# Sending the maxima earlier and moving weight rounding to ScalarE in a gated cross-attention block

## The chip, the cores and the metric

The kernel runs on one core of one Trainium2 chip. The metric is the time of one execution on the device in microseconds (us), the median of several runs. One more execution was taken with the hardware profiler; the rows below are from that one. In them PE is TensorE's matmuls, PEld its weight loads, DVE VectorE, ACT ScalarE, POOL GpSimd and SPq the queue of SyncE, which only sends transfers here.

## The reference

Eight images (NB = 8) of 100 queries (LQ) with 256 features look at 361 keys (LK) each, with 16 heads of 16 features, and then pass a feed-forward layer with ternary weights.

```python
x = x + tanh(g_xattn[0]) * xattn(layernorm(x), ctx)      # 16 heads
x = x + tanh(g_ffn[0]) * ffn(layernorm(x))
# xattn
q, k, v = query @ wq.T + bq, value @ wk.T + bk, value @ wv.T + bv
ctx = softmax(q @ k.T / 4) @ v;  return ctx @ dense.T + bd
# ffn: bitlinear twice, with gelu between
xq = act_quant(rmsnorm(x))           # rounds x * 127/max|x|
wq = clip(round(w / mean|w|), -1, 1) * mean|w|
h = gelu(xq @ w1q.T + b1);  return bitlinear(h, w2, b2)
```

## The kernel before

The work is a pipeline of ten steps, n = -2 to 7, written out by hand for every engine. In step b the attention of image b runs, while the raw scores and maxima of image b + 1, the projections of image b + 2 (one key half of b + 3 among them), the up projection of image b - 1 and the down projection of image b - 2 run beside it. Steps 1 to 6 are built alike ("grouped": units of scores in pairs); steps -2 to 0 fill the pipeline, step 7 and a tail drain it. Each engine has a queue in program order; semaphores tie the queues together, and a wait stops everything behind it on its engine.

Queries and keys are split into three bf16 parts (`part0`, `residue`, `part1`, `residue`), and SP sends the parts into the stacks `stk_q` and `stk_k` (`stack`, L426 and L431), from which scores are made. Scores are made twice: `scores_q` (L1460, queries by keys, `ps_s`, three banks) only for the row maxima, which DVE takes (`maxes`, L981), and `scores_k` (L1518, keys by queries, `ps_t`) for the exponentials on ACT (`exps`, L729), which `mix` (L1539) multiplies with the values. The negated maxima go into the second scores as two more rows: DVE makes `nm` in two bf16 parts (`minus_max`, L986 and L987), PE transposes it (`mT`, L1499), DVE copies it out (`mT_evict`, L1013), and SP sends it into `stk_q` (`maxima`, L437). The next step's first `scores_k` waits for that transfer. A step is cut into twelve units u (`UNITS`); numbers such as `K_AT`, `Q1T_AT`, `KN_AT` say at which unit another image's work stands in the queue, and `HEADS_BY` how many heads of raw scores are made by then.

At the end of a step PE makes the last mixes, the transposition of nm, the last values (L1424), the turned attention result (`rawT`, L1547, behind ACT's copy `raw`, L875), the down projection (`down_mm`, L1601, into bank 0 of `ps_s`) and `cnT` (L1555); the next step opens with two units of `scores_k`, `dense` (L1564) and two raw scores.

POOL adds biases to the residual stream (`x1_bias` L589 and `x_bias` L583) as the last things of its step. The weights of the feed-forward layer are made ternary once: magnitudes on ACT (`magnitudes`, L764) and their sum on PE (`weight_sum`, L1494), the scale on DVE (`weight_scale`), rounding on POOL (`ternary` stage 0), bounding on DVE (`bounded`, L1210) and the shift back to whole numbers on POOL (`ternary` stage 1). w1's run from step 0 to step 1, w2's from step 1 to step 2. `fill` (L1722) makes matmuls whose result nobody reads; before the change it stands in the tail only.

Of the kernel before, what the change touches and what calls it, by code (L numbers as in the profile page):

```python
# [23 lines left out]
ALU = mybir.AluOpType  # L24
# [3 lines left out]
NB, LQ, D = 8, 100, 256  # L28
# [43 lines left out]
def build(nc, x, ctxT, wT, w1T, w2T, cols, rows, out):  # L72
    ctx = ExitStack()
    with ctx:
# [74 lines left out]
        rounded = (wt, wjunk)  # L149
# [141 lines left out]
        LATER = 2  # L291
# [11 lines left out]
        class Step:  # L303
            def __init__(self, n, base):
# [5 lines left out]
                self.grouped = 0 < n < NB - 1  # L310
                self.up = 0 <= n - 1 < NB
# [29 lines left out]
        FILL = (8, 4, 6)  # L341

# [35 lines left out]
        def _(sp):  # L378
# [60 lines left out]
            def step(st):  # L439
# [10 lines left out]
                if b == 0:  # L450
                    sp.dma_start(w2_sb[:, :, :], w2T).then_inc(s_w2, 16)
# [10 lines left out]
                if b == 0:  # L462
                    sp.dma_start(row_sb[:, R1:R1 + F], rows[R1:R1 + F].partition_broadcast(P)).then_inc(s_b1, 16)
# [15 lines left out]
        def _(gp):  # L479
# [123 lines left out]
            def step(st):  # L603
# [1205 lines left out]
```

## Time and profile before

| what | value |
|---|---|
| median of 3 runs | 218.05 us (216.15 to 218.1) |
| the profiled execution's own time | 215.69 us |
| span of its instructions | 213.9 us |
| mean granted clock of TensorE | 0.933 of 2.4 GHz |
| busy share PE, DVE, ACT, POOL | 85%, 76%, 62%, 34% |
| starts of steps 1 to 7 (first scores_k) | 48.71, 73.42, 95.50, 115.62, 135.74, 154.83, 173.21 us |

The time holds the span and 1.8 us around it. The start of a step is the start of its first `scores_k` on PE; the stretches of the rows below are cut there. A granted clock of 1.00 is 2.4 GHz, 0.50 is 1.2 GHz.

### The profile page before, as it was taken

To read this page: it belongs to the slowest core of one execution; us is meant where nothing else is said; L and a number is where in the kernel's file an instruction comes from. 1 tells how busy PE (TensorE), PEld (TensorE's weight loads), DVE (VectorE), ACT (ScalarE), POOL (GpSimd) and SP (SyncE) were. 2 spreads that over 40 slices of the span, in tenths; PEclk is the share of its full clock that TensorE was granted. 3 is DMA by queue.
4 is the path that set the end of the run, shared out by engine and by line. 5 is a ranking of instruction groups with operands and counts; after the bars stand their busy time and mean duration, and the time that the engine had idled before them with its cause. 6 is when DMAs were issued, how large, how long until landed. Compare 5 with 4: busy or idle time off the path is not lost.

```text
span 213.9 us, 5027 instructions
## 1 busy us (share of the span) xinstructions
PE 181.7 (85%) x1855; PEld 120.8 (57%) x1855; DVE 161.9 (76%) x492; ACT 132.4 (62%) x246; POOL 72.9 (34%) x88
## 2 busy tenths in 40 slices
PE   8799998858997698889989998999878969974792
PEld 8456645346773475567757765685655545451251
DVE  3763696945589889989898989889799875238882
ACT  2226635951558676597789778867974695580620
POOL 7051542392059205730480076009403201400310
PEclk9999999995899999999999999999999996589558
DMA  5655999965042504133432244105500000000001
GB/s 156 232 157 146 226 199 311 344 188 168 3 131 83 142 3 129 53 107 88 121 107 77 74 135 133 42 0 144 142 22 2 3 22 3 0 0 0 19 0 41
DMA packets 19268, 21.12 MB, mean 99 GB/s; under 512 B 2388, under 2 KB 17172, under 8 KB 18988
## 3 DMA queue, kind: packets, MB, share of 16 engines
q1 hardware_dynamic: 18786, 20.60, 33.9%
q8 instruction: 15, 0.25, 0.5%
q10 hardware_dynamic: 458, 0.20, 0.4%
q14 instruction: 9, 0.07, 0.1%
HBM read 7.84 MB, written 0.82 MB: 40 GB/s over the span
## 4 chain that ended last, share of the span: by engine, by line
PE 42%; DVE 26%; issue 12%; DMA 9%; SPq 4%; ACT 3%; POOL 2%; DVEq 0%; POOLq 0%; ACTq 0%
DVE mx L981 10%; PE ps_m L1401 7%; PE ps_s L1460 6%; PE ps_t L1518 5%; PE ps_o L1539 5%; DMA stk_q<-nmT 5%; PE ps_m L1432 3%; PE ps_m L1413 3%; DVE hb L1123 3%; PE ps_m L1564 3%; DMA w_sb<-wT 3%; DVE nm L986 2%; DMA stk_q<-parts 2%; SPq L426 2%; DVE wjunk L1210 1%
## 5 line engine op out<-in xcount | busy, mean ns | idle before, releaser
L729 ACT ACTIVATE pr<-ps_t 128x400 f32<-128x400 f32 (+1 forms) x96 | 44.1, 503 | 28.9 <-PE ps_t L1518 28.7
L981 DVE TENSOR_REDUCE mx<-ps_s 100x1 f32<-100x361 f32 x112 | 54.9, 525 | 8.8 <-PE ps_s L1460 8.1
L1460 PE MATMUL ps_s<-stk_k,stk_q 96*128 96x361 bf16 x112 | 30.5, 325 | 5.8 <-DVE mx L981 3.9
L595 POOL TENSOR_SCALAR xq<-xc,fq 100x256 f32<-100x256 f32 x7 | 3.4, 480 | 82.3 <-DVE fq L1114 82.3
L1539 PE MATMUL ps_o<-pr,va 128*32 128x100 f32 (+1 forms) x768 | 30.4, 266 | 1.1 <-ACT pr L729 1.1
L1518 PE MATMUL ps_t<-stk_q,stk_k 98*128 98x100 bf16 x384 | 28.4, 215 | 2.8 <-DMA stk_q<-nmT 2.0
L1518 PEld LDWEIGHTS ps_t<-stk_q,stk_k 98*128 98x128 bf16 x384 | 22.5, 101 | 11.5 <-DMA stk_q<-nmT 3.4
L1401 PE MATMUL ps_m<-ctx_sb,w_sb 128*128 128x361 f32 x64 | 23.5, 492 | 0.8 <-DMA ctx_sb<-ctxT 0.8
L1539 PEld LDWEIGHTS ps_o<-pr,va 128*32 128x32 f32 (+1 forms) x768 | 16.1, 112 | 9.3 <-issue 3.8
L1460 PEld LDWEIGHTS ps_s<-stk_k,stk_q 96*128 96x128 bf16 x112 | 10.0, 100 | 18.7 <-DVE mx L981 14.5
L664 ACT ACTIVATE kqf<-ps_m,col_sb 128x361 f32<-128x361 f32 x16 | 9.0, 562 | 18.2 <-PE ps_m L1401 18.2
L1432 PE MATMUL ps_m<-w_sb,ctx_sb 128*128 128x256 f32 (+1 forms) x60 | 15.6, 382 | 0.0
L1401 PEld LDWEIGHTS ps_m<-ctx_sb,w_sb 128*128 128x128 f32 x64 | 12.0, 199 | 5.8 <-issue 1.7
L1123 DVE SCALAR_TENSOR_TENSOR hb<-ps_m,dq,row_sb 100x512 f32<-100x512 f32 x14 | 10.4, 742 | 6.0 <-PE ps_m L1583 6.0
L564 POOL TENSOR_TENSOR res<-kqf,parts 128x978 f32<-128x978 f32 x6 | 11.9, 1979 | 5.3 <-ACT parts L695 5.3
L567 POOL TENSOR_TENSOR parts<-res,parts 128x978 bf16<-128x978 f32 x6 | 11.6, 1940 | 3.8 <-ACT parts L700 3.8
L995 DVE TENSOR_REDUCE mx<-ps_s 100x1 f32<-100x361 f32 x16 | 7.9, 527 | 6.2 <-PE ps_s L1477 4.6
L1432 PEld LDWEIGHTS ps_m<-w_sb,ctx_sb 128*128 128x128 f32 (+1 forms) x60 | 10.4, 182 | 1.8
L1564 PE MATMUL ps_m<-w_sb,cnT 128*100 128x256 f32 x32 | 9.5, 425 | 0.9 <-DVE cnT L1270 0.9
L1583 PE MATMUL ps_m<-w1q,q1T 128*128 128x512 bf16 x28 | 9.2, 412 | 0.3 <-ACT q1T L768 0.3
L1413 PE MATMUL ps_m<-xnT,w_sb 128*128 128x100 f32 x60 | 8.5, 283 | 0.3 <-ACT xnT L675 0.3
L1102 DVE TENSOR_REDUCE big<-hg 100x1 f32<-100x1024 f32 x7 | 8.5, 1210 | 0.0
(205 smaller groups left out, 348.0 us busy)
## 6 DMA issues: line engine op xcount, KB each, us to landing
stk_k<-parts SPq DMA_DIRECT2D x42, 180.5 KB, 2.8
stk_q<-parts SPq DMA_DIRECT2D x46, 64.0 KB, 2.4
ctx_sb<-ctxT SPq DMA_DIRECT2D x8, 361.0 KB, 4.5
stk_k<-parts SPq DMA_DIRECT2D x12, 90.2 KB, 2.2
w_sb<-wT SPq DMA_DIRECT2D x4, 256.0 KB, 5.2
w_sb<-w1T SPq DMA_DIRECT2D x1, 1024.0 KB, 7.1
w_sb<-w2T SPq DMA_DIRECT2D x1, 1024.0 KB, 11.6
out<-yo SPq DMA_DIRECT2D x8, 100.0 KB
```

Source lines behind the costliest of these rows:

```text
L564: nc.gpsimd.tensor_tensor(res[:, :], kqf[:, b % 2], parts[:, 0], ALU.subtract).then_inc(r1_done, 1)
L567: nc.gpsimd.tensor_tensor(parts[:, 2], res[:, :], parts[:, 1], ALU.subtract).then_inc(p2_done, 1)
L729: nc.scalar.activation(pr[0:KEYS[c], u % EXPS, :], ps_t[0:KEYS[c], u % 2, 0:G * LQ], ACT.Exp, scale=SCALE).then_inc(exp_done, 1)
L981: V.reduce_max(mx[:, s:s + 1], ps_s[0:LQ, s % 3, 0:LK], AX_X).then_inc(s_read, 1)
L1123: V.scalar_tensor_tensor(out=hb[:, at_], in0=ps[0:LQ, :], scalar=dq[:, 0:1], in1=b1[0:LQ, at_], op0=ALU.mult, op1=ALU.add).then_inc(free[s ...
L1401: last = MM(ps[:, 0:LK], w_sb[:, 1, c, half * P:(half + 1) * P], ctx_sb[:, b % RING, c, :], start=(c == 0), stop=(c == CH - 1))
L1413: last = MM(to[:, half * LQ:(half + 1) * LQ], w_sb[:, 0, c, half * P:(half + 1) * P], xnT[:, c, :], start=(c == 0), stop=(c == CH - 1))
L1432: last = MM(ps[0:KEYS[k], at_:at_ + D], ctx_sb[:, b % RING, c, KOFF[k]:KOFF[k] + KEYS[k]], w_sb[:, 2, c, :], start=(c == 0), stop=(c == CH ...
L1460: MM(ps_s[:, s % 3, 0:LK], stk_q[0:TR, b % RING, s, :], stk_k[0:TR, b % RING, s, :], start=True, stop=True).then_inc(s_full, 1)
L1518: last = MM(ps_t[:, u % 2, j * LQ:(j + 1) * LQ], stk_k[:, b % RING, s, KOFF[c]:KOFF[c] + P], stk_q[:, b % RING, s, 0:LQ], start=True, stop ...
L1539: last = MM(ps_o[32 * j:32 * j + 32, g * LQ:(g + 1) * LQ], va[0:KEYS[c], b % 2, c, s, :], pr[0:KEYS[c], u % EXPS, j * LQ:(j + 1) * LQ], st ...
L1564: last = MM(ps[0:LQ, 0:D], cnT[:, c, :], w_sb[:, 3, c, :], start=(c == 0), stop=(c == CH - 1))
```

## The change

- SP sends w2's load in step 0 behind the maxima of image 1 (it stood ahead of image 2's stacks).
- POOL waits for `nm_ready` ahead of `x1_bias` and `x_bias` in steps 0 to 6.
- On DVE `mT_evict` follows `minus_max` at once; the second hidden half, the last values and `norm` come behind it, `norm` behind `normalize`.
- On PE the last pair of `scores_k` of a grouped step (units 10 and 11) stands ahead of the raw scores of unit 10. The first two raw scores of an image are made at the end of the step before (steps 1 to 5), ahead of the next step's `scores_k` and `dense`. The down projection goes to bank 2.
- The second key half of image 3 (`Kx`) is made at the end of step 0 instead of in step 1, on PE and ACT.
- w1: ACT shifts it back, in halves at units 3 and 7 of step 1 (`ternary_w1`). w2: ACT takes its magnitudes at units 4 and 5 of step 1 (they stood ahead of the step) and rounds it in halves, at unit 9 of step 1 and unit 3 of step 2 (`round_w2`); POOL keeps the rounding of w1 and the shift of w2.
- Step 7 gets five fill matmuls behind its first `dense`.

```diff
@@ Step @@
+                self.ahead_of = 2 if 1 < n < NB - 1 else 0
@@ SyncE, step @@
-                if b == 0:
-                    sp.dma_start(w2_sb[:, :, :], w2T).then_inc(s_w2, 16)
                 if st.kqv:
                     stack(b + 2, 0)
...
                 if st.maxs and b >= 0:
                     maxima(b + 1, st)
                 if b == 0:
+                    sp.dma_start(w2_sb[:, :, :], w2T).then_inc(s_w2, 16)
@@ GpSimd, step @@
                 if st.up:
                     up(b - 1)
-                if b == 1:
-                    ternary(0, 1)
                 if st.kqv:
                     residue(b + 2, 1)
-                if b == 1:
-                    ternary(1, 0)
                 if st.down:
                     down(b - 2)
                 if b == 2:
-                    ternary(1, 1)
+                    ternary_w2()
                 if st.kqv:
                     residue(b + 2, 2)
+                if st.maxs:
+                    gp.wait_ge(nm_ready, b + 1)
                 if st.up:
                     x1_bias(b - 1)
@@ ScalarE @@
+            def ternary_w1(half):
+                act.wait_ge(w1_bounded, 1)
+                at_ = slice(half * F, (half + 1) * F)
+                nc.scalar.activation(w1q[:, :, :].rearrange("p c f -> p (c f)")[:, at_], wt[:, at_], ACT.Copy, bias=-ROUND
+                                     ).then_inc(w1_ready, 1)
+            def round_w2(half):
+                act.wait_ge(w_scaled, 2)
+                at_ = slice(half * F, (half + 1) * F)
+                nc.scalar.activation(wjunk[:, at_], w2_sb[:, :, :].rearrange("p c f -> p (c f)")[:, at_], ACT.Copy,
+                                     scale=wscale[:, 1:2], bias=ROUND).then_inc(w2_rounded, 1)
                 if b == 1:
-                    magnitudes(1, 0)
-                    magnitudes(1, 1)
+                    k_evict(3, STEPS[2], "Kx")
...
+                    if b == 1 and u in (3, 7):
+                        ternary_w1((u - 3) // 4)
+                    if b == 1 and u in (4, 5):
+                        magnitudes(1, u - 4)
+                    if (b, u) in ((1, 9), (2, 3)):
+                        round_w2(b - 1)
@@ VectorE, step @@
                 if st.maxs:
                     minus_max(b + 1)
+                if st.maxs:
+                    mT_evict(b + 1, st)
                 if st.up:
                     hidden(st, 1)
                 if st.maxs:
+                    values(b + 1, st, "V2")
+                if b == 0:
+                    weight_scale(0, st)
+                if st.attn:
+                    normalize(b, st)
                     if st.ahead:
                         norm(b + 3)
-                    if b == 0:
-                        weight_scale(0, st)
-                    mT_evict(b + 1, st)
-                    values(b + 1, st, "V2")
-                if st.attn:
-                    normalize(b, st)
@@ TensorE @@
             def down_mm(st):
                 pe.wait_ge(s_read, NH * min(st.n + 2, NB))
-                bank = 1 if st.n == NB - 1 else 0
+                pe.wait_ge(nm_moved, min(st.n + 1, NB - 1))
+                bank = 1 if st.n == NB - 1 else 2
+            def pair_of(b, u, st):
+                scores_k(b, u)
+                scores_k(b, u + 1)
+                if u % MIXES == 0:
+                    for before in range(max(u - MIXES, 0), u):
+                        mix(b, before, st)
@@ TensorE, step @@
                         dense(b - 1, step_before(st))
-                        if b == 1:
-                            weight_sum(1, st)
+                        if b == NB - 1:
+                            pe.wait_ge(y_ready, NB - 3)
+                            fill(LAST_FILL)
...
+                        if st.grouped and u == LAST_PAIR:
+                            pair_of(b, u, st)
                         if u > K_AT:
                             scores_q(b + 1, st.heads_by(u), st.heads_by(u + 1))
...
+                    if b == 1 and u == KN_AT:
+                        weight_sum(1, st)
...
                 if st.attn:
                     cnT_(b, st)
+                if b + 1 < NB:
+                    scores_q(b + 2, 0, STEPS[b + 3].ahead_of)
```

TensorE at units 9 to 11 of step 3 before the change (L1583 up projection, L1460 raw scores, L1518 scores_k, L1539 mixes, L1591 the turned input of the down projection).

```order
L1583 MATMUL ps_m<-w1q,q1T 128x512 x2
L1460 MATMUL ps_s<-stk_k,stk_q 128x361 x3
L1583 MATMUL ps_m<-w1q,q1T 128x512 x2
L1518 MATMUL ps_t<-stk_q,stk_k 128x100 x8
L1539 MATMUL ps_o<-pr,va 32x100 x8
L1591 MATMUL ps_m<-identb,q 128x100 x8
```

The same units of the changed kernel, whose lines are shifted (L1611 up, L1546 scores_k, L1567 mixes, L1488 raw scores).

```order
L1611 MATMUL ps_m<-w1q,q1T 128x512 x2
L1546 MATMUL ps_t<-stk_q,stk_k 128x100 x8
L1567 MATMUL ps_o<-pr,va 32x100 x8
L1488 MATMUL ps_s<-stk_k,stk_q 128x361 x3
L1611 MATMUL ps_m<-w1q,q1T 128x512 x2
L1619 MATMUL ps_m<-identb,q 128x100 x8
```

The last pair of scores_k went, with a pair of mixes, ahead of three raw scores and of the second half of the up projection.

TensorE over the border of steps 3 and 4 before the change (L1555 cnT, L1564 dense, L1401 keys, L1390 xT).

```order
L1555 MATMUL ps_m<-ident,cn 128x100 x2
L1518 MATMUL ps_t<-stk_q,stk_k 128x100 x8
L1564 MATMUL ps_m<-w_sb,cnT 100x256 x2
L1460 MATMUL ps_s<-stk_k,stk_q 128x361 x2
L1401 MATMUL ps_m<-ctx_sb,w_sb 128x361 x2
L1390 MATMUL ps_m<-ident,xn 128x100 x2
```

The same border in the changed kernel (L1583 cnT, L1592 dense, L1430 keys, L1419 xT).

```order
L1583 MATMUL ps_m<-ident,cn 128x100 x2
L1488 MATMUL ps_s<-stk_k,stk_q 128x361 x2
L1546 MATMUL ps_t<-stk_q,stk_k 128x100 x8
L1592 MATMUL ps_m<-w_sb,cnT 100x256 x2
L1430 MATMUL ps_m<-ctx_sb,w_sb 128x361 x2
L1419 MATMUL ps_m<-ident,xn 128x100 x2
```

Two raw scores of the next image came from behind dense to ahead of the step's first scores_k.

ScalarE from step 0's last copy (L875) to part 0 (L695) in step 1, before the change (L764 magnitudes, L729 exponentials, L664 a key half, L675 the turned input, L669 and L670 queries).

```order
L875 ACTIVATE raw<-ps_o 128x400
L764 ACTIVATE wjunk,wsum<-w_sb 128x1024 x2
L729 ACTIVATE pr<-ps_t 128x400
L729 ACTIVATE pr<-ps_t 105x400
L664 ACTIVATE kqf<-ps_m,col_sb 128x361
L675 ACTIVATE xnT<-ps_m 128x200
L729 ACTIVATE pr<-ps_t 128x400 x2
L669 ACTIVATE kqf<-ps_m,col_sb 128x100
L670 ACTIVATE kqf<-ps_m,col_sb 128x100
L729 ACTIVATE pr<-ps_t 105x400
L729 ACTIVATE pr<-ps_t 128x400
L695 ACTIVATE parts<-kqf 128x978
```

The changed kernel in step 1 from the second pair of exponentials on (L732 exponentials, L773 `ternary_w1`, L698 part 0, L767 magnitudes, L666 a key half).

```order
L732 ACTIVATE pr<-ps_t 128x400 x2
L671 ACTIVATE kqf<-ps_m,col_sb 128x100
L672 ACTIVATE kqf<-ps_m,col_sb 128x100
L773 ACTIVATE w1q<-wt 128x1024
L732 ACTIVATE pr<-ps_t 105x400
L732 ACTIVATE pr<-ps_t 128x400
L698 ACTIVATE parts<-kqf 128x978
L767 ACTIVATE wjunk,wsum<-w_sb 128x1024 x2
L732 ACTIVATE pr<-ps_t 128x400
L732 ACTIVATE pr<-ps_t 105x400
L666 ACTIVATE kqf<-ps_m,col_sb 128x361
L773 ACTIVATE w1q<-wt 128x1024
```

The magnitudes moved in between the third and the fourth pair of exponentials, and passes over half of w1 stand behind the queries and behind the key half; one over half of w2 follows behind part 1.

VectorE at the end of step 4 before the change (L986, L987 nm; L1123 hidden half; L975 norm; L1013 nmT; L1021 values; L1048, L1058 normalize).

```order
L986 TENSOR_SCALAR nm<-mx 100x16
L987 SCALAR_TENSOR_TENSOR nm<-mx,nm 100x16
L1123 SCALAR_TENSOR_TENSOR hb<-ps_m,dq,row_sb 100x512
L975 TENSOR_SCALAR xn<-x_sb,mv,rstd 100x256
L1013 COPY nmT<-ps_s 32x100
L1021 TENSOR_TENSOR va<-ps_s,row_sb 128x16x16
```

The same place of the changed kernel.

```order
L1008 TENSOR_SCALAR nm<-mx 100x16
L1009 SCALAR_TENSOR_TENSOR nm<-mx,nm 100x16
L1035 COPY nmT<-ps_s 32x100
L1145 SCALAR_TENSOR_TENSOR hb<-ps_m,dq,row_sb 100x512
L1043 TENSOR_TENSOR va<-ps_s,row_sb 128x16x16
L1070 RECIPROCAL rden<-ps_m 100x16
L1080 TENSOR_TENSOR cn<-ps_m,rden 100x256
L997 TENSOR_SCALAR xn<-x_sb,mv,rstd 100x256
```

nmT's copy went from the fifth place to the third, and norm behind the normalized result.

## Rows read from the trace of the kernel before

**Rows 1.** Windows by step: stretch, length, busy us, granted clock, DMA share, GB/s.
```profile
48.71:73.42 24.71, 21.33 (x211) 14.80 (x212) 18.32 (x51) 13.36 (x25) 10.79 (x9) 0.87 0.35 99
...
73.42:95.50 22.08, 19.30 (x223) 13.47 (x223) 20.23 (x54) 15.65 (x29) 9.49 (x8) 1.00 0.30 85
...
115.62:135.74 20.12, 18.97 (x224) 13.50 (x224) 17.56 (x52) 15.95 (x30) 7.19 (x7) 1.00 0.36 101
...
173.21:189.00 15.79, 13.60 (x164) 7.31 (x162) 7.27 (x26) 10.30 (x19) 3.30 (x5) 0.68 0.03 8
```

**Rows 2.** Waits: waiting line, releaser: us in total, times, longest.
```profile
PE ps_s L1499 <- DVE nm L987: 5.5, 5, 2.2
```

**Rows 3.** Timeline, end of step 4: start, us, engine, line; idle before in brackets.
```profile
130.19 0.90 ACT L729 ACTIVATE pr<-ps_t 105x400 f32<-105x400 f32 x2 [1.03 <-PE ps_t L1518]
...
131.11 0.73 POOL L589 TENSOR_TENSOR xb<-x,b2g 100x256 f32<-100x256 f32 x1
...
131.17 0.70 DVE L986 TENSOR_SCALAR nm<-mx 100x16 bf16<-100x16 f32 x1
...
131.91 0.65 DVE L987 SCALAR_TENSOR_TENSOR nm<-mx,nm 100x16 bf16<-100x16 f32 x1
...
132.35 0.60 SPq L431 DMA_DIRECT2D stk_q<-parts  x1
...
132.61 0.22 PE L1499 MATMUL ps_s<-identb,nm 100*32 100x100 bf16 x1 [0.85 <-DVE nm L987]
...
133.67 0.66 SPq L437 DMA_DIRECT2D stk_q<-nmT  x1
...
135.22 0.36 PE L1555 MATMUL ps_m<-ident,cn 100*128 100x100 f32 x2
```

**Rows 4.** Timeline, end of step 0, DVE.
```profile
42.69 0.18 DVE L987 SCALAR_TENSOR_TENSOR nm<-mx,nm 100x16 bf16<-100x16 f32 x1
```

**Rows 5.** Transfers of line 431, over the whole program.
```profile
DMA to landing us min/median/max: 2.0/2.5/4.8
```

**Rows 6.** Timeline, end of step 1, POOL and DVE.
```profile
67.67 1.91 POOL L567 TENSOR_TENSOR parts<-res,parts 128x978 bf16<-128x978 f32 x1
...
67.75 1.86 DVE L986 TENSOR_SCALAR nm<-mx 100x16 bf16<-100x16 f32 x1
```

**Rows 7.** Timeline, ACT: a magnitude, a key half, part 0 in step 4.
```profile
43.92 1.06 ACT L764 ACTIVATE wjunk<-w_sb 128x1024 f32<-128x1024 f32 x1
...
55.07 0.56 ACT L664 ACTIVATE kqf<-ps_m,col_sb 128x361 f32<-128x361 f32 x1 [4.91 <-PE ps_m L1401]
...
122.19 1.02 ACT L695 ACTIVATE parts<-kqf 128x978 bf16<-128x978 f32 x1
```

**Rows 8.** DMA issues: KB each, median us from issue to landing.
```profile
w_sb<-w1T SPq DMA_DIRECT2D x1, 1024.0 KB, 7.1
...
w_sb<-w2T SPq DMA_DIRECT2D x1, 1024.0 KB, 11.6
```

**Rows 9.** Windows around step 1's start and step 1's end; then timeline of PE.
```profile
45.30:48.71 3.41, 0.47 (x3) 0.21 (x2) 1.24 (x5) 0.81 (x2) 3.23 (x4) 0.97 0.59 154
...
68.00:71.40 3.40, 1.15 (x11) 0.90 (x6) 3.35 (x5) 1.91 (x4) 2.95 (x3) 1.00 0.68 182
...
48.71 0.85 PE L1518 MATMUL ps_t<-stk_q,stk_k 98*128 98x100 bf16 x8 [1.98 <-DMA stk_q<-nmT]
...
52.42 2.61 PE L1401 MATMUL ps_m<-ctx_sb,w_sb 128*128 128x361 f32 x4
...
125.26 1.38 PE L1401 MATMUL ps_m<-ctx_sb,w_sb 128*128 128x361 f32 x4
```

**Rows 10.** Timeline, PE and ACT in step 7, and fills in the tail.
```profile
176.10 0.38 PE L1539 MATMUL ps_o<-pr,va 128*32 128x100 f32 x8 [1.10 <-ACT pr L729]
...
180.70 0.50 ACT L729 ACTIVATE pr<-ps_t 105x400 f32<-105x400 f32 x1 [0.44 <-PE ps_t L1518]
...
192.73 1.89 PE L1722 MATMUL ps_s<-w1q,identb 128*128 128x512 bf16 x8
```

More of the change, by code:

```diff
@@ L630, in step @@
                     x_bias(0)
-                    ternary(0, 0)
+                    round_w1()
                 if st.attn and b != 0:
@@ L690, in part0 @@
                 act.wait_ge(free[st.bank("Q")], st.before("Q") + 1)
-                act.wait_ge(free[st.bank("K1")], st.before("K1") + 1)
+                second, name = (step_before(st), "Kx") if b == 3 else (st, "K1")
+                act.wait_ge(free[second.bank(name)], second.before(name) + 1)
                 first, name = (step_before(st), "Kn") if b > 2 else (st, "K0")
@@ L851, in step @@
                         magnitudes(0, u - 10)
-                    if st.kqv and u == (6 if b == 0 else K_AT):
+                    if st.kqv and b != 1 and u == (6 if b == 0 else K_AT):
                         k_evict(b + 2, st, "K1")
@@ L1241, in step @@
                 done = early
-                for job, after in (("V01", st.v_heads), ("w0", 0), ("w1", NH - 6 if b == 2 else 0), ("h0", st.heads_by(H0_AT + 1)),
+                for job, after in (("V01", st.v_heads), ("s1", st.heads_by(KN_AT + 1) if b == 1 else 0), ("w0", 0), ("w1", NH - 6 if b == 2 else 0), ("h0", st.heads_by(H0_AT + 1)),
                                    ("", NH)):
@@ L1394, in keys @@
                 ps = take(pe, st, name)
-                half = 1 if name == "K1" else 0
+                half = 1 if name in ("K1", "Kx") else 0
                 if half == 0:
@@ L1602, in down_mm, with fill @@
                 last.then_inc(y_full, 1)
+            def fill(count):
+                for _ in range(count):
+                    MM(ps_s[:, 2, :], identb[:, :], w1q[:, 0, 0:512], start=True, stop=True)
             def first_step(st):
@@ L1698, in step @@
                         down_T(b - 2, st)
-                    if st.grouped and u % 2 == 0:
-                        scores_k(b, u)
-                        scores_k(b, u + 1)
-                        if u % MIXES == 0:
-                            for before in range(max(u - MIXES, 0), u):
-                                mix(b, before, st)
+                    if st.grouped and u % 2 == 0 and u != LAST_PAIR:
+                        pair_of(b, u, st)
                 for before in range(UNITS - (MIXES if st.grouped else 1), UNITS):
@@ L1715, in step @@
                     cnT_(b, st)
+                if b + 1 < NB:
+                    scores_q(b + 2, 0, STEPS[b + 3].ahead_of)
                 if st.attn and not st.maxs:
                     dense(b, st)
-            def fill(count):
-                for _ in range(count):
-                    MM(ps_s[:, 2, :], identb[:, :], w1q[:, 0, 0:512], start=True, stop=True)
             def tail():
```

76 lines of the change are left out of this document (41 added, 35 removed).

## The prediction

> **What bounds the kernel now.** I read the windows by step first, then the waits, then the timeline round the end of a step, and last the granted clock. The windows [rows 1] show a pipeline of steps, one for each image: 24.71, 22.08 and 20.12 us for steps 1, 2 and 4, and 15.79 us for the part of step 7 up to 189 us. In step 4 TensorE is busy 18.97 of 20.12 us, so its queue is the bound and a step can give back at most 1.15 us. The waits [rows 2] say what it stands for: 5.5 us in five pieces for the negated maxima (nm, DVE), the longest 2.2 us. The end of step 4 [rows 3] shows how. The two instructions that make nm start at 131.17 and 131.91 and take 0.70 and 0.65 us, the first ending when the first of POOL's two bias additions ends (131.11 + 0.73 = 131.84), the second beside the second. Where no bias addition runs beside it, at the end of step 0, the second takes 0.18 us [rows 4]; I take the same for the first. PE's transposition stands 0.85 us for them and starts at 132.61. The row of nmT is sent by SP at 133.67, and the next step's first scores cannot start before it lands. Two stretches run at the lower clock, 1.2 GHz: the start of step 1 (mean 0.87 in that step) and most of step 7 (0.68) [rows 1].
>
> **Steps 3 to 5.** With the biases held until nm is ready, the pair takes 131.17 to about 131.56 instead of 132.56: 1.0 us sooner. PE cannot use more than its 0.85 us of standing. Then other things are late: SP sends the last stack row at 132.35 for 0.60 us [rows 3], so nmT leaves at 133.0 at the earliest instead of 133.67, 0.67 us sooner. It leaves that early because its copy now stands ahead of the second hidden half and of norm on DVE. In PE's queue two scores of the next step (s = 0, 1) now stand ahead of scores_k, and they need that last stack. PE comes to them at 135.22 + 0.36 - 0.85 = 134.73; the stack lands 2.0 to 4.8 us, in the middle 2.5 us, after it is sent [rows 5], so at 134.85. So between 0.67 and 0.85 us come back in a step, and I take 0.8: **2.4 us** for three steps, with 0.3 and 1.15 for each step as ends. The last pair of exponentials now starts before scores 13 to 15. ACT stood 1.03 us for it at 130.19 [rows 3]; it is the cover of the table load and of raw behind it, which else would hold the turned result once nm no longer does. The scores that are pushed back by the pair and its mixes meet DVE while it is at the first hidden half, so nm starts no later than before. Bank 2 for the down projection costs nothing: nmT is copied out long before.
>
> POOL's wait holds x1_bias and x_bias, and behind them the next step's `up`, which waits anyway for a factor that DVE makes in the middle of the next step; the residual reads xb only behind dense.
>
> **Step 1, the end.** Here nm waits not for the biases but for POOL's second residue, 67.67 to 69.58, which holds the first instruction for 1.86 us [rows 6]. That residue is late because POOL also turns w1 to ternary and rounds w2 ahead of it. Both go to ACT. ACT was busy 13.36 us in step 1 [rows 1]. It gains two magnitudes (1.06 us each [rows 7], moved in from ahead of the step), two halves of w1 and one of w2, whose nearest row is the same magnitudes' 1.06 us (no row shows these instructions; an estimate, ends 0.9 and 1.3), and loses one key eviction (0.56): 13.36 + 2.1 + 3.2 - 0.6 = 18.1 us. In step 4 ACT stands 20.12 - 15.95 = 4.2 us for others [rows 1]. If it stands as long in step 1, the step takes 22.3 us; since the added work covers a little of that standing I take 22.1, so **2.6 us** less. The ends are 4.0 less (step 1 as short as a later step, plus half a microsecond for the sum of w2's magnitudes on PE and its scale on DVE) and nothing at all.
>
> **Step 1, the start.** It begins when nmT lands, and SP sends that after the stacks of image 2 as before; w2's issue was not ahead of it in time, so I give that edit no gain by itself. Nor a loss, if w2 lands before ACT comes to its magnitudes. They stand behind part 0, which in step 4 ends 122.19 + 1.02 - 115.74 = 7.5 us into the step, and here behind a half of w1 too, so 8.5 us in [rows 7]. w2 is sent right behind nmT, which leaves some 2 us ahead of the step. With w1's 7.1 us it lands 5 us into the step; with w2's own 11.6 us of before, which it spent behind other loads, 9.6 us in [rows 8], and then step 1 loses 1.1 us. I take the first, since little stands ahead of it. What matters more is the clock. In the 3.41 us before the step PE worked 0.47 us, with a last wait of 1.98 us, and the step then ran at half clock: eight score matmuls 0.85 us, four key matmuls 2.61 us, against 1.38 us in step 4 [rows 9]. The changed kernel puts those key matmuls into that hole, so PE works about 1.8 us of it. The nearest row where the clock held is 68.00 to 71.40: 1.15 us of work in 3.40 and clock 1.00 [rows 9]. I take it that the clock holds. If not, 0.13 x 24.71 = 3.2 us of PE time is lost as before, less the 2.61 - 1.38 = 1.2 us that the moved key matmuls no longer lose: 2.0 us of the 2.6 are gone.
>
> **Step 2.** POOL turns w2 to ternary in this step as before, so its residue is late as before and stays in the way of nm's first instruction; only the biases leave the way of the second. Half of the 0.8 us of a later step, **0.4 us**, ends 0 and 0.9. The half of w2 that ACT rounds here (1.06 us) lies in ACT's standing, 22.08 - 15.65 us [rows 1].
>
> **Step 6** has no stall of nm; only the earlier last pair of exponentials helps (ACT's 1.03 us as upper end): **0.4 us**.
>
> **Step 7.** PE stands 1.10 us for the first exponentials [rows 10], and of the whole stretch the clock has 0.68 [rows 1]. The change puts five wide matmuls there: 1.89 / 8 x 5 = 1.18 us [rows 10], so 0.1 us too much. If the clock holds, the 0.32 x 15.79 = 5.05 us of PE time that are lost come back. PE and ACT take turns: in a unit ACT works 0.50 us and stands 0.44 us for PE [rows 10], so 0.44 / 0.94 = 0.47 of PE's loss is on the path, 2.4 us, and **2.3 us** net. Ends: 0.1 us lost, and 5.
>
> **The Trainium skill against this.** The rows show a fall of the clock after a wait of 1.10 us among short matmuls. The Trainium skill, page "TensorE: Matmul & The Clock Gate", section "Why this matters for your kernels", ties the fall to long idle gaps between bursts of matmuls. By it neither hole need be the cause, the fill would do nothing, and the sum would be the third case below. The trace speaks against it in step 7, where the gap was short (1.10 us, [rows 10]), and for it in step 1 (1.98 us, [rows 9]).
>
> **Sum.** 2.6 + 0.4 + 2.4 + 0.4 + 2.3 = 8.1 us from the profiled execution's 215.69 us gives 207.6. The median, 218.05, stands 2.36 us above that execution; I leave this distance: **210.0 us**. If it was chance, 207.6 is the result.
>
> **Rivals.**
> One stretch of low clock stays: 210.0 + 2.0 (step 1) or + 2.3 (step 7), so 212. For it: the first hole is still half empty. Chance 0.25.
> Both stay: 214.3. Chance 0.13.
> A new wait takes the place of nm: the stacks and nmT, which SP sends one after another, land so late that PE stands for them as long as it did for nm. Steps 2 to 6 then give nothing: 210.0 + 3.2 = 213.2. For it: the margin above is 0.1 us. Against: at the middle landing of 2.5 us the margin just holds. Chance 0.12.
> Slower: the two early scores stand ahead of everything at the end of steps 2 to 5. With the longest landing, 4.8 us, PE stands 132.35 + 4.8 - 134.73 = 2.4 us at each of the four: 210.0 + 9.7 = 219.7. It decides from a landing of 4.4 us on (2.0 us a step). Against: 2.5 is the middle, and nothing large is loaded there. Chance 0.05.
> The forecast itself: 0.45.
>
> **Range and chances.** 1% of 218.05 is 2.2 us, about what a measurement of this kernel tells from no change. The forecast and the first three rivals are all below 215.9. Since this sum lays four queues, I move a tenth from there to no change: faster 0.84, same 0.11, slower 0.05. The range goes from 206.5 (the distance to the median was chance, and step 7 gives a microsecond more) to 214.5 (both low stretches stay).
>
> **What would show it.** Right: nm's two instructions at 0.2 us each in steps 2 to 6; steps 3 to 5 at 19.3 us; step 1 at about 22 us with full clock at its start and ACT with hardly a gap; the part of step 7 that follows at clock 1.0 and some 2 us shorter. Wrong: PE standing for stk_q at the end of steps 2 to 5; ACT standing for w2; the exponentials of step 1 behind the rounding by more than the step has; a low clock moved to another place, as in the tail.

## The result, and the profile after

| | before | after |
|---|---|---|
| four executions of each, taken together: median, us | 217.21 (216.15 to 218.1) | 205.93 (204.37 to 207.53) |
| ratio, 95% interval | | 0.946 (0.937 to 0.955) |
| all executions of the study: median, us | 216.18 (64, 210.51 to 219.51) | 205.46 (10, 203.97 to 207.53) |
| profiled execution: time, span, us | 215.69, 213.9 | 205.69, 203.8 |

The change is faster by 11.3 us at the first count. The prediction was 210.0, 206.5 to 214.5: the direction is right, the time is 0.6 us below the range. In a later set the same two kernels had a ratio of 0.969 (0.964 to 0.975): the ratio leaves out executions over 1.5% above the fastest of their kernel, and the first four of the kernel before held none of its shorter ones.

Windows by step of the changed kernel, cut as in [rows 1] (stretch, length, busy us of PE, PEld, DVE, ACT, POOL, granted clock, DMA share, GB/s). The first seven are steps 1 to 6 and step 7 up to the last copy of the attention result, the last is the tail.

```profile
48.66:69.02 20.36, 17.54 (x209) 12.12 (x210) 17.46 (x53) 17.39 (x31) 6.94 (x7) 1.00 0.52 171
69.02:91.47 22.45, 20.38 (x226) 14.36 (x224) 19.67 (x54) 17.05 (x31) 9.54 (x8) 0.92 0.29 83
91.47:111.08 19.61, 18.83 (x226) 13.54 (x223) 17.27 (x54) 16.42 (x30) 7.11 (x7) 1.00 0.38 103
111.08:130.38 19.30, 18.78 (x226) 13.53 (x225) 16.61 (x52) 16.07 (x29) 7.25 (x7) 1.00 0.37 104
130.38:148.76 18.38, 17.62 (x222) 12.67 (x219) 16.18 (x50) 15.36 (x29) 7.11 (x7) 1.00 0.33 89
148.76:167.54 18.78, 16.82 (x204) 11.69 (x204) 16.18 (x50) 12.25 (x23) 3.35 (x5) 0.91 0.03 8
167.54:180.06 12.52, 10.96 (x169) 6.25 (x167) 7.27 (x26) 9.65 (x18) 3.32 (x5) 1.00 0.04 10
180.06:203.80 23.74, 14.82 (x74) 7.57 (x74) 16.81 (x68) 9.10 (x16) 2.49 (x3) 0.78 0.05 14
```

The stretches of before that [rows 1] does not hold: steps 3, 5 and 6, step 7 up to the last copy, and the tail.

```profile
95.50:115.62 20.12, 18.97 (x223) 13.49 (x224) 17.55 (x52) 16.12 (x30) 7.06 (x7) 1.00 0.36 100
...
135.74:154.83 19.09, 17.74 (x219) 12.75 (x220) 16.96 (x50) 15.14 (x29) 7.06 (x7) 1.00 0.31 86
154.83:173.21 18.38, 15.93 (x208) 10.79 (x207) 15.98 (x50) 11.98 (x23) 3.30 (x5) 1.00 0.03 8
173.21:188.74 15.53, 13.60 (x164) 7.31 (x162) 7.27 (x26) 10.04 (x19) 3.30 (x5) 0.67 0.03 8
188.74:213.90 25.16, 15.02 (x74) 7.85 (x74) 16.82 (x68) 9.10 (x16) 2.49 (x3) 0.77 0.05 13
```

Against the step starts of before, where the 10.1 us of span went, in us:

| | predicted | before | after | gained |
|---|---|---|---|---|
| step 1 | 2.6 | 24.71 | 20.36 | 4.35 |
| step 2 | 0.4 | 22.08 | 22.45 | -0.37 |
| steps 3, 4, 5 | 2.4 | 20.12, 20.12, 19.09 | 19.61, 19.30, 18.38 | 2.04 |
| step 6 | 0.4 | 18.38 | 18.78 | -0.40 |
| step 7 to its last copy | 2.3 | 15.53 | 12.52 | 3.01 |
| tail | 0 | 25.16 | 23.74 | 1.42 |

The sum of steps is 10.05 where 8.1 was predicted. Steps 1 and 7 have full clock now; steps 2 and 6, which had 1.00, have 0.92 and 0.91.

The waits of PE, changed kernel (waiting line, releaser: us in total, times, longest):

```profile
PE ps_s L1488 <- DVE mx L1003: 3.7, 5, 1.7
...
PE ps_s L1527 <- DVE nm L1009: 1.7, 5, 0.3
...
PE ps_s L1488 <- DMA stk_q<-parts: 0.6, 2, 0.4
```

PE's wait for nm fell from 5.5 us [rows 2] to 1.7. A wait for the last stack row is new at the end of a step, and small: 0.6 us in two pieces, at the ends of steps 3 and 4. The wait for maxima (L1003) is now the largest.

The end of step 4 in the timeline, the place of [rows 3]:

```profile
126.39 0.17 DVE L1008 TENSOR_SCALAR nm<-mx 100x16 bf16<-100x16 f32 x1
...
126.59 0.17 DVE L1009 SCALAR_TENSOR_TENSOR nm<-mx,nm 100x16 bf16<-100x16 f32 x1
...
126.82 0.22 PE L1527 MATMUL ps_s<-identb,nm 100*32 100x100 bf16 x1 [0.34 <-DVE nm L1009]
126.85 0.73 POOL L593 TENSOR_TENSOR xb<-x,b2g 100x256 f32<-100x256 f32 x1 [0.61 <-DVE nm L1009]
...
127.44 0.60 SPq L435 DMA_DIRECT2D stk_q<-parts  x1
...
128.08 0.66 SPq L441 DMA_DIRECT2D stk_q<-nmT  x1
...
130.06 0.48 PE L1488 MATMUL ps_s<-stk_k,stk_q 96*128 96x361 bf16 x2 [0.16 <-DMA stk_q<-parts]
```

nm's two instructions take 0.17 us each, POOL's bias starts behind them, and nmT leaves as soon as SP's last stack row does (127.44 + 0.60). At the border PE stands 0.16 us for that row, landed 2.6 us after it was sent.

The end of step 1, the place of [rows 6], and before it ACT's last two waits of the step:

```profile
51.66 0.34 ACT L677 ACTIVATE xnT<-ps_m 128x200 f32<-128x200 f32 x1 [1.71 <-PE ps_m L1419]
53.72 0.35 ACT L671 ACTIVATE kqf<-ps_m,col_sb 128x100 f32<-128x100 f32 x1 [0.83 <-PE ps_m L1442]
...
63.20 1.92 POOL L570 TENSOR_TENSOR parts<-res,parts 128x978 bf16<-128x978 f32 x1 [2.79 <-ACT parts L703]
64.84 0.30 DVE L1008 TENSOR_SCALAR nm<-mx 100x16 bf16<-100x16 f32 x1
65.18 0.17 DVE L1009 SCALAR_TENSOR_TENSOR nm<-mx,nm 100x16 bf16<-100x16 f32 x1
```

POOL's second residue is over at 65.12, so it takes 0.13 us from nm where it took 1.68. ACT's row at 53.72 is the last with a wait until the step's end: ACT is the bound of step 1, as forecast.

Step 2, DVE, POOL and PE, then the granted clock in windows of 1 us:

```profile
78.46 2.61 DVE L1238 TENSOR_SCALAR wjunk<-wjunk 128x1024 f32<-128x1024 f32 x1
78.48 2.04 POOL L567 TENSOR_TENSOR res<-kqf,parts 128x978 f32<-128x978 f32 x1
...
82.32 0.68 DVE L1238 TENSOR_SCALAR wjunk<-wjunk 128x1024 f32<-128x1024 f32 x1
```
```profile
81.57 0.33 PE L1488 MATMUL ps_s<-stk_k,stk_q 96*128 96x361 bf16 x1 [1.71 <-DVE mx L1003]
```
```profile
81.00:82.00 1.00, 0.43 (x7) 0.43 (x8) 1.00 (x4) 0.00 (x0) 0.98 (x1) 1.00 0.34 93
82.00:83.00 1.00, 1.00 (x24) 0.70 (x21) 1.00 (x3) 0.97 (x3) 0.00 (x0) 0.68 0.25 68
83.00:84.00 1.00, 1.00 (x7) 0.43 (x4) 0.84 (x2) 1.00 (x2) 0.92 (x1) 0.50 0.00 0
```

The same bounding of half of w2 takes 0.68 us alone and 2.61 us beside POOL's first residue. Behind it the maxima come late, PE stands 1.71 us, and then runs at 1.2 GHz. The Trainium skill, page "SBUF — State Buffer", section "Who interferes with whom", has a DVE `tensor_scalar` in a mode with two ports and GpSimd contend for a shared pair of ports, which whoever issues first holds for its whole instruction. The trace agrees that one waits for the other: the bounding ends 0.55 us after the residue does. Which was first it doesn't tell, since the two start 0.02 us apart. The same stall stood in step 2 of the kernel before, where the clock held behind it (1.00 in [rows 1]):

```profile
83.23 2.62 DVE L1210 TENSOR_SCALAR wjunk<-wjunk 128x1024 f32<-128x1024 f32 x1
...
86.35 0.33 PE L1460 MATMUL ps_s<-stk_k,stk_q 96*128 96x361 bf16 x1 [1.71 <-DVE mx L981]
```

### The profile page after: what moved, and what is told of

It reads as the page before. It is cut to its first block, busy times and chain, and to the rows that moved or that the text cites. A ratio compares the mean times of both kernels' runs of the same rounds, so it can differ in the third digit from the quotient of the medians.

```text
span 203.8 us, 5043 instructions
## 1 busy us (share of the span) xinstructions
PE 178.8 (88%) x1860; PEld 119.8 (59%) x1860; DVE 159.1 (78%) x492; ACT 136.9 (67%) x250; POOL 69.3 (34%) x86
## 4 chain that ended last, share of the span: by engine, by line
PE 50%; DVE 18%; issue 11%; ACT 8%; DMA 6%; SPq 4%; POOL 2%; ACTq 0%; DVEq 0%; POOLq 0%
PE ps_m L1430 7%; PE ps_o L1567 6%; DVE mx L1003 6%; PE ps_s L1488 6%; PE ps_t L1546 5%; PE ps_m L1461 5%; PE ps_m L1442 4%; DMA w_sb<-wT 3%; DMA stk_q<-parts 3%; PE ps_m L1592 2%; PE ps_s L1453 2%; ACT pr L732 2%; SPq L430 2%; PE ps_s L1630 1%; DVE wjunk L1238 1%
## 5 line engine op out<-in xcount | busy, mean ns | idle before, releaser
L1003 DVE TENSOR_REDUCE mx<-ps_s 100x1 f32<-100x361 f32 x112 | 54.9, 526 | 6.1 <-PE ps_s L1488 5.0
L732 ACT ACTIVATE pr<-ps_t 128x400 f32<-128x400 f32 (+1 forms) x96 | 44.4, 508 | 19.0 <-PE ps_t L1546 18.5
L1488 PE MATMUL ps_s<-stk_k,stk_q 96*128 96x361 bf16 x112 | 29.2, 326 | 4.9 <-DVE mx L1003 3.7
L1567 PE MATMUL ps_o<-pr,va 128*32 128x100 f32 (+1 forms) x768 | 29.8, 263 | 0.5 <-ACT pr L732 0.5
L1546 PE MATMUL ps_t<-stk_q,stk_k 98*128 98x100 bf16 x384 | 27.2, 209 | 0.8 <-DMA stk_q<-nmT 0.6
L1546 PEld LDWEIGHTS ps_t<-stk_q,stk_k 98*128 98x128 bf16 x384 | 22.0, 99 | 8.8 <-issue 2.5
L1430 PE MATMUL ps_m<-ctx_sb,w_sb 128*128 128x361 f32 x64 | 23.4, 492 | 1.0 <-DMA ctx_sb<-ctxT 1.0
L1567 PEld LDWEIGHTS ps_o<-pr,va 128*32 128x32 f32 (+1 forms) x768 | 16.3, 111 | 9.2 <-ACT pr L732 2.8
L666 ACT ACTIVATE kqf<-ps_m,col_sb 128x361 f32<-128x361 f32 x16 | 9.0, 564 | 14.3 <-PE ps_m L1430 14.3
L1488 PEld LDWEIGHTS ps_s<-stk_k,stk_q 96*128 96x128 bf16 x112 | 9.4, 100 | 14.3 <-DVE mx L1003 9.2
L1461 PE MATMUL ps_m<-w_sb,ctx_sb 128*128 128x256 f32 (+1 forms) x60 | 17.2, 413 | 0.0
L1430 PEld LDWEIGHTS ps_m<-ctx_sb,w_sb 128*128 128x128 f32 x64 | 11.8, 196 | 5.8 <-issue 1.6
L1461 PEld LDWEIGHTS ps_m<-w_sb,ctx_sb 128*128 128x128 f32 (+1 forms) x60 | 11.3, 197 | 2.3 <-issue 0.3
L1592 PE MATMUL ps_m<-w_sb,cnT 128*100 128x256 f32 x32 | 8.6, 391 | 1.6 <-DVE cnT L1299 1.6
L1611 PE MATMUL ps_m<-w1q,q1T 128*128 128x512 bf16 x28 | 8.8, 397 | 0.7 <-ACT q1T L785 0.7
```

What stands on the lines that cost most here:

```text
L732: nc.scalar.activation(pr[0:KEYS[c], u % EXPS, :], ps_t[0:KEYS[c], u % 2, 0:G * LQ], ACT.Exp, scale=SCALE).then_inc(exp_done, 1)
L1003: V.reduce_max(mx[:, s:s + 1], ps_s[0:LQ, s % 3, 0:LK], AX_X).then_inc(s_read, 1)
L1430: last = MM(ps[:, 0:LK], w_sb[:, 1, c, half * P:(half + 1) * P], ctx_sb[:, b % RING, c, :], start=(c == 0), stop=(c == CH - 1))
L1461: last = MM(ps[0:KEYS[k], at_:at_ + D], ctx_sb[:, b % RING, c, KOFF[k]:KOFF[k] + KEYS[k]], w_sb[:, 2, c, :], start=(c == 0), stop=(c == CH ...
L1488: MM(ps_s[:, s % 3, 0:LK], stk_q[0:TR, b % RING, s, :], stk_k[0:TR, b % RING, s, :], start=True, stop=True).then_inc(s_full, 1)
L1546: last = MM(ps_t[:, u % 2, j * LQ:(j + 1) * LQ], stk_k[:, b % RING, s, KOFF[c]:KOFF[c] + P], stk_q[:, b % RING, s, 0:LQ], start=True, stop ...
```

## The experiments

Step lengths are those of each profile; the times of the changed kernel to compare with are 205.46 (10 executions), of the kernel before 216.18 (64).

**The clock at the start of step 1.** Image 3's second key half goes back into step 1.

```diff
-                keys(3, st, "Kx")
...
-                    if st.kqv and b != 1 and u == K_AT:
+                    if st.kqv and u == K_AT:
                         keys(b + 2, st, "K1")
```

> The changed kernel with image 3's second key half back in step 1 (PE and ACT), where it stood before the change. Theory: the four key matmuls in the hole at the end of step 0 keep the clock; without them step 1 starts at 1.2 GHz again, its first key or raw-score matmuls take about twice as long, and step 1 goes from 20.4 to 22.5 to 24 us, the whole from 205.9 to 208 to 209.5. Rival: the clock holds anyway, since the other moves changed what stands there; then step 1 gets the 1.4 us of matmuls back at most, 0 to 1.4 us on the whole, with the granted clock at 1.00 in its first 7 us.

206.76 us (205.81 to 207.33). The clock fell for some 3.5 us:

```profile
48.95:71.17 22.22, 20.21 (x213) 13.67 (x215) 16.51 (x51) 17.74 (x32) 6.91 (x7) 0.92 0.47 154
```

The clock fell as the first theory said, for less than it said: step 1 took 22.22 us, just under its 22.5 to 24, and the whole grew by 1.3 us, to less than its 208. But the key matmuls do not decide the clock alone: over all profiles it held at step 1's start in 8 of 10 with them and in 1 of 7 without.

**The weight work of step 1.** All of it goes back, w2's load too.

```diff
-                    if b == 1 and u in (3, 7):
-                        ternary_w1((u - 3) // 4)
...
+                if b == 1:
+                    pool_ternary_w1()
                 if st.kqv:
                     residue(b + 2, 1)
+                if b == 1:
+                    pool_round_w2()
```

> The changed kernel with all the weight work at its places of before: w2's load ahead of image 2's stacks, w2's magnitudes ahead of step 1, w1's shift and w2's rounding on POOL, w2's sum and scale at the start of step 1. Theory: POOL's second residue of step 1 comes late again and holds the first instruction of nm for 1.5 to 2 us at the end of step 1; step 1 goes from 20.4 to 22 to 22.7 us, the whole to about 207.5 to 208.2. Rival: the clock alone made step 1 shorter; then step 1 stays within 0.6 us of 20.4.

208.97 us (204.41 to 209.46). The residue is back in nm's way:

```profile
68.62 1.92 POOL L571 TENSOR_TENSOR parts<-res,parts 128x978 bf16<-128x978 f32 x1
68.86 1.71 DVE L1021 TENSOR_SCALAR nm<-mx 100x16 bf16<-100x16 f32 x1
```

Step 1 took 24.59 us, but at 0.79, since the clock fell for ten microseconds here; so the mechanism is shown and its price is not. One of the four executions took 204.41 us, less than the median of the changed kernel, so that price may be small on the whole; in the profile step 2 took 21.37 us where the changed kernel took 22.45. The reverse edit is the weight work alone, added to the kernel before:

> The kernel before with the weight work alone moved as in the change (w2's load behind the maxima, w2's magnitudes at units 4 and 5, w1's shift and w2's rounding on ACT). Theory: POOL's second residue of step 1 no longer holds the first instruction of nm, which takes 0.6 us or less instead of 1.86; step 1 is 1 to 2 us shorter than with the rounding on POOL at the same clock, so 20.5 to 21.5 us where the clock holds and 22 to 23.5 where it falls at the start; the other steps stay as before. Rival: ACT's added 5 us end up on the path, and step 1 stays at 22 us or more at full clock.

```profile
49.35:69.83 20.48, 18.33 (x211) 12.54 (x212) 16.74 (x51) 17.68 (x32) 6.93 (x7) 1.00 0.53 170
```

Step 1 takes 20.48 us at full clock, nm's first instruction 0.45; steps 2 to 6 are those of before within 0.1. The theory holds, and its rival, ACT's added work on the path, falls. Against the 24.71 us of before that is 4.23 less, but there the clock was 0.87, and no profile has step 1 of before at full clock. An estimate: if all of the 0.13 x 24.71 = 3.2 us of PE time that were lost there were on the path, 1.0 us would be left for the weight work. So its share lies between 1.0 and 4.2 us, and the clock at the start, which held in this profile without the key half, has the rest. The whole has 211.99 us, 207.62 to 214.77 with the clock (0.98 to 0.92), against 215.50 for the 17 executions of before beside it.

**POOL's wait for nm.** Taken out of the changed kernel, then added alone to the kernel before:

```diff
-                if st.maxs:
-                    gp.wait_ge(nm_ready, b + 1)
                 if st.up:
                     x1_bias(b - 1)
```

> The changed kernel without POOL's wait for the negated maxima ahead of its bias additions. Theory: the two instructions of nm take 0.6 to 0.7 us each again in steps 3 to 5 instead of 0.2, PE stands 0.5 to 0.85 us for them, and each of these steps is 0.5 to 0.8 us longer; the whole is 1.5 to 4 us longer. Rival: the copy of nmT that now stands directly behind nm, and the early scores, were what mattered: each step within 0.2 us of 19.6, 19.3 and 18.4.

> The kernel before with one edit: POOL waits for the negated maxima ahead of its bias additions. Theory: nm's two instructions take 0.2 us each, PE no longer stands 0.85 us for them in steps 3 to 5, and then stands for nmT instead, whose copy still has the second hidden half and norm ahead of it on DVE: 0.2 to 0.6 us a step, 0.6 to 2.5 us on the whole of 217.2. Rival: the wait alone gives all of it, 0.8 us or more in each of steps 2 to 5, 3.5 us or more on the whole. Second rival: nothing, within 0.5 us.

Without it, 206.40 us (205.96 to 206.87); the end of step 4:

```profile
125.99 0.56 DVE L1006 TENSOR_SCALAR nm<-mx 100x16 bf16<-100x16 f32 x1
...
126.59 0.65 DVE L1007 SCALAR_TENSOR_TENSOR nm<-mx,nm 100x16 bf16<-100x16 f32 x1
...
127.29 0.22 PE L1525 MATMUL ps_s<-identb,nm 100*32 100x100 bf16 x1 [1.20 <-DVE nm L1007]
```

Steps 3 to 5 took 19.88, 20.05 and 19.14: 0.27, 0.75 and 0.76 longer, 1.78 together; the theory holds in steps 4 and 5 and is too high for step 3. The whole is only 0.9 us above 205.46, where it said 1.5 to 4: in this profile steps 1, 2 and 6 took 19.72, 21.81 and 17.81 us, 2.25 less than in the first profile of the changed kernel. Alone in the kernel before the wait gave 0.84, 0.43 and 0.31 in steps 3 to 5, 1.58 together, between its theory and its rival, so it needs little help from the copy's new place. The whole was 210.75 (209.23 to 215.82), against 214.85 for the 13 executions of before beside it; what makes up the rest of that difference was not taken apart (the profile has step 7 at 1.00).

**The early scores and the last pair.**

```diff
-                self.ahead_of = 2 if 1 < n < NB - 1 else 0
+                self.ahead_of = 0
```

> The changed kernel with the first two raw scores of an image back behind dense. Theory: at the end of steps 3 and 4 PE stands 0.16 to 0.41 us for the last stack row ahead of them, so without them these steps end 0.1 to 0.4 us sooner, but the scores then stand in the next step: the whole within 1 us of 205.9. Rival: the wait on the stacks took what nm gave back, and every step from 3 to 5 is 0.5 us or more shorter without the early scores.

```diff
-                        if st.grouped and u == LAST_PAIR:
-                            pair_of(b, u, st)
...
-                    if st.grouped and u % 2 == 0 and u != LAST_PAIR:
+                    if st.grouped and u % 2 == 0:
                         pair_of(b, u, st)
```

> The changed kernel with the last pair of exponentials' scores back behind the raw scores of units 10 and 11. Theory: ACT stands about 1 us for the last pair again, and its table load and its copy of the attention result come later, so that PE stands for that copy where it stood for nm: 0.3 to 0.5 us a step in steps 1 to 6, 1.8 to 3 us on the whole. Rival: the copy has slack; every step within 0.2 us of the changed kernel's.

Without early scores 205.52 us (205.04 to 206.75), steps 3 to 5 at 19.66, 19.31 and 18.71: they neither cost nor give in steps 3 and 4, where the theory had them cost 0.1 to 0.4, and give 0.33 in step 5. With the pair back 205.32 (204.25 to 207.64), steps 3 to 6 at 19.27, 19.27, 18.61 and 18.06 (17.82 is step 6 of the changed kernel at full clock): the sooner pair gives a quarter of a microsecond in each of steps 5 and 6, nothing in step 4, and costs 0.34 in step 3. The theory on the pair falls.

**The fills.**

```diff
-        LAST_FILL = 5
+        LAST_FILL = 0
```

> The changed kernel without the five fill matmuls of step 7. Theory: the fills keep the clock there; without them the clock falls to 0.50 some 5 us into step 7, and the part of step 7 up to the last copy of the attention result takes 15 to 15.5 us instead of 12.5, the whole 208 to 209. Rival: the clock holds without them, and the step is 0.1 to 1.2 us shorter than with them.

204.59 us (204.49 to 204.77), and step 7:

```profile
166.31:178.52 12.21, 9.73 (x163) 5.79 (x162) 7.27 (x26) 9.65 (x19) 3.32 (x5) 1.00 0.04 10
```

Full clock without them, and 0.31 us shorter. The theory falls for the changed kernel. So the kernel before was profiled again:

> The kernel before, unchanged, profiled once more. Theory: its low clock in step 7 was a draw of that one execution (the same step ran at 1.00 without fills in two kernels); then this one has step 7 at 12.5 us and 1.00, and 210 to 213 us of span. Rival: step 7 of this kernel falls as a rule, because of what stands before it; then it takes 15 to 15.5 us again at 0.6 to 0.7.

Its step 7, and the wait of [rows 10] in it:

```profile
173.18:185.79 12.61, 9.73 (x163) 5.79 (x162) 7.27 (x26) 10.03 (x18) 3.31 (x5) 1.00 0.04 10
```
```profile
176.08 0.38 PE L1539 MATMUL ps_o<-pr,va 128*32 128x100 f32 x8 [1.10 <-ACT pr L729]
```

The same kernel, the same wait of 1.10 us, and this time the clock held: 12.61 instead of 15.53 us, and a span of 209.4 instead of 213.9. Against a second profile of the changed kernel (203.4 us of span, run at the end of this section) the gain is 6.0 us in place of 10.1: 3.9 in step 1, 2.3 in steps 3 to 5, 0.6 in step 6, 0.1 in step 7, and 0.9 lost in the tail. Three kernels ask what keeps the clock: fills alone, the sooner pair alone, and the changed kernel without either.

> The kernel before with the five fills in step 7 alone. Theory: they close the hole of 1.10 us, so the upper group of the times of before (about 215 to 219.5) goes, and all executions lie between 211 and 214. Rival: the upper group has another cause, and the times spread as those of before, 211.5 to 219.5.

> The kernel before with the last pair of scores_k of a grouped step ahead of the raw scores of unit 10, alone. Theory: the hole at the start of step 7 is 0.70 instead of 1.10 us and the clock holds there in most executions; the median falls to 211 to 213.5, and step 6 is 0.3 to 0.6 us shorter. Rival: the times spread as those of before, with half of them above 214.5.

> The changed kernel without the five fills and with the last pair of scores_k back at its old place, so that PE stands 1.10 us for the first exponentials of step 7, as in the kernel before. Theory: a hole of 1.10 us there lets the clock fall in a part of the executions, one of 0.70 or none does not: the times fall into two groups, one near 204.5 and one 3 us or more above it. Rival: other parts of the change keep the clock; all executions lie within 204 to 206.

| kernel | wait ahead of step 7's mixes | executions | median | range |
|---|---|---|---|---|
| before | 1.10 | 64 | 216.18 | 210.51 to 219.51 |
| before and fills | none | 12 | 212.74 | 211.77 to 214.75 |
| before and sooner pair | 0.43 | 12 | 212.74 | 210.21 to 216.34 |
| changed | none | 10 | 205.46 | 203.97 to 207.53 |
| changed, no fills | 0.70 | 4 | 204.59 | 204.49 to 204.77 |
| changed, no fills, pair back | 1.11 | 6 | 207.28 | 204.79 to 210.83 |

Above 214.8 us stand 41 of 64 executions of before (15 of the 23 beside the two edited kernels), none of 12 with fills, one of 12 with the sooner pair. Each edit alone takes 3.4 us off the median of before. Neither makes the short executions shorter (the lowest are 211.77 and 210.21 us, against 210.51): what goes is the upper group. With both, the fills are too many: without them step 7 is 0.31 us shorter. But a wait of 1.10 us is not the whole condition. Of the five profiles that have it (before twice, the weight work alone, POOL's wait alone, the last row) the clock fell behind it in one, and with the sooner pair, behind 0.43 us, it still fell in the profile (0.87 in step 7, 13.44 us). The last kernel shows no two groups as its theory had them: five of its six executions lie between 204.79 and 207.39 us, one at 210.83. Its median is 1.8 us above that of the changed kernel, but its profile has step 7 at 1.00, and step 1 starts at 50.41 us instead of 48.66, after a fall of the clock in step 0 of some ten microseconds (between three and four in the changed kernel), and neither edit touches that step.

**A version that beats both.** The changed kernel with norm of image 3 ahead of w1's scale (it took 2.23 us beside POOL's rounding), w2's bounding moved away from POOL's residue (half 0 to the end of step 1, half 1 ahead of the seventh maximum of step 2), and 19 fills in the tail; then the same without step 7's fills, beside the changed kernel once more.

```diff
-        FILL = (8, 4, 6)
+        FILL = (19, 4, 6)
...
+                if b == 0:
+                    norm(3)
                     weight_scale(0, st)
+                if b == 1:
+                    bound_w2(0)
...
+                if b == 2:
+                    bound_w2(1).then_inc(w2_bounded, 1)
```

> The changed kernel with three edits in separate places: norm of image 3 ahead of the scale of w1 in step 0 (it took 2.23 us beside POOL's rounding of w1); the bounding of w2 on DVE away from POOL's first residue (half 0 at the end of step 1, half 1 ahead of the seventh maximum of step 2); 19 fills instead of 8 at the start of the tail. Theory: step 2's 2.6 us bounding and the half clock behind it go, so step 2 is 1.5 to 2.5 us shorter than 22.45; the clock stays at 1.00 in the tail, which is 1 to 2 us shorter than 23.74; step 1 gains 0 to 0.5. The whole 201.5 to 203.5. Rival: each place has another wait right behind, and the whole stays above 204.5.

> The changed kernel with the three mends of the run before (norm of image 3 ahead of w1's scale, w2's bounding away from POOL's residue, 19 fills at the start of the tail), and without the five fills of step 7. Theory: the clock of step 7 holds without them, the step takes 12.2 us, and the whole is 0.3 us shorter than with them: 201.5 to 203.5. Rival: the clock of step 7 falls in some executions, and the median is above 204.

> The changed kernel, unchanged, once more. Theory: what differs between executions is where the clock falls; steps with full clock come within 0.2 us of the first profile (19.6, 19.3, 18.4 for steps 3 to 5), step 6 takes 17.8 where it holds and 18.8 where it falls, and the median is 205 to 206.5. Rival: the first runs were a fast draw, and the median is 207 or more.

203.70 us (201.79 to 204.72) with the fills, just over the range expected; without them 202.40 (201.61 to 204.69), against 205.20 (203.97 to 206.91) for the changed kernel beside it. Step 2 with the mend:

```profile
77.33 0.69 DVE L1238 TENSOR_SCALAR wjunk<-wjunk 128x1024 f32<-128x1024 f32 x1
```
```profile
68.99:89.14 20.15, 18.60 (x225) 13.52 (x223) 18.16 (x53) 16.74 (x31) 9.43 (x8) 1.00 0.32 92
```

The bounding takes 0.69 us, the clock holds, and the step is 1.9 to 2.3 us shorter than in the two profiles of the changed kernel (22.05 and 22.45). The tail's clock went from 0.78 to 0.93, its length only from 23.74 to 23.59 (24.33 in the other profile), where 1 to 2 us less were expected: PE is not its bound.

## Why the prediction was wrong in size

The miss is 4.07 us: 210.0 against 205.93. Half of it is a step that had nothing to do with the change.

- **The distance to the median failed.** "The median, 218.05, stands 2.36 us above that execution; I leave this distance." Three executions had set that median. Over 64 it is 216.18, 0.49 above the profiled one; after the change it is 0.24 above at the first count. That is some 2.1 us of the miss. The prediction named the alternative, 207.6; the other 1.9 us are the sum (10.05 gained, 8.1 predicted): step 1, the tail and step 7 gave 1.75, 1.42 and 0.71 more than their terms, steps 2 to 6 together 1.93 less.
- **Step 1 was mis-sized:** 4.35 for 2.6. ACT is the bound, but it was busy 17.39 us, not 18.1 (instructions back to back overlap in the records: the rows of the step add up to 19.8 us and cover 17.39; and I added durations), and stood 2.97, not 4.0. The price was taken from a step in which ACT waits for other work. Other profiles of the changed kernel and its variants with full clock in step 1 have 19.52 to 20.36 us. That w2 lands in time was right (4.7 us from issue to landing in the profile after); the start of step 4 that the working took, 115.74, is 115.62 in the rows, which changes nothing. The clock held at its start, as assumed; where it doesn't, the profiles show 0.79 (weights on POOL) and 0.92. How much of the 4.35 is the weight work and how much the clock stays open, within the bounds given above.
- **Step 2 failed:** -0.37 for 0.4 (0.03 gained in the second profile), and the reason was wrong. I let POOL's residue stay in nm's way; nm's two instructions took 0.17 us each there. The step gained nothing since the bounding of w2 in its middle sets it, a stall that was there before too (2.62 us, and 1.71 of PE's standing) and that I did not look for; the mend shows it.
- **Steps 3 to 5 were right:** 2.04 for 2.4, by POOL's wait. The early scores and the sooner pair, which the working leaned on, add almost nothing there. The rival in which PE stands for the stacks came true for 0.6 us in all. The working said that at the middle landing the margin just holds; its own figures, 134.73 for PE and 134.85 for the stack, have PE stand 0.12 us, and it stood 0.16 and 0.41.
- **Step 6** lost 0.40 in this profile because the clock fell behind two waits for maxima of 0.62 and 0.65 us; where it held the step took 17.82, a gain of 0.56 for the 0.4 predicted. The sooner pair, which was to give it, gives 0.24 of that by the kernel with the pair back (18.06), and 0.34 alone in the kernel before (18.04).
- **Step 7:** 3.01 for 2.3, and the reading was half right. The low clock was real, and in the kernel before the fills alone take away the executions above 214.8 us. But the row came from one execution, the second profile of the same kernel doesn't have it (there the step gained 0.1), and the sooner pair alone would have done nearly as much. "0.47 of PE's loss is on the path" was low: the fall cost 15.53 - 12.61 = 2.92 us, where that share gave 2.4. The rule that was weighed against the fills, from the Trainium skill, page "TensorE: Matmul & The Clock Gate", section "Why this matters for your kernels", ties a fall to long idle gaps. Here one came behind 1.10 us, and the rival drawn from it, by which the fills would do nothing, didn't happen in the kernel before.
- **The tail** gave 1.42 that no term had: 0.78 is a shorter way from the last addition to the end (3.15 us, now 2.37), the rest is not traced. The kernel before had 23.61 in its second profile and the changed kernel 24.48, so this is not the change's.

## What to carry to other kernels

Before a term is built on one low stretch of the clock, see whether other executions of the same kernel have it: their spread of times and clocks tells it, and so does a second profile. Count what an engine does in a step by the union of its records and its standing by the step at hand, not by a neighbour that is bound elsewhere. When a stall at the end of a step is removed, look through the whole step for the next longest wait: here it was one DVE instruction beside one POOL instruction.

## What had not been expected of the hardware

- A row-for-row equal stretch (a wait of 1.10 us behind the four matmuls of `dense`, to within 0.02 us) was followed by 1.2 GHz in one execution and by 2.4 GHz in another. The wait of 1.71 us in step 2 was followed by full clock in the kernel before and by half clock in the changed one. Likewise at step 1's start: a wait of 2.13 us was followed by full clock in the kernel without fills, one of 2.18 us by half clock in the kernel without early scores. What decides between them stays open.
- The falls lasted from about 3.5 us (step 1 with the key half back) to 10 (weights on POOL); one of 0.91 in step 6 cost 0.96 us of 17.82, the one of step 2 in two profiles cost nothing that can be told (22.42 us at 0.92 and at 1.00), since DVE sets that step.
